# Front stages woven between expert units, on five engines, in a fused conv and mixture-of-experts block

## The chip, the cores and the metric

The kernel runs on one core of a Trainium2 chip. The metric is the device time of one execution in microseconds. Engines: TensorE (PE; its weight loads are PEld), VectorE (DVE), ScalarE (ACT), GpSimd (POOL) and SyncE (SP), which issues most DMAs. Each has a queue of its own that it works through in order; semaphores tie the queues together.

## The reference

`x` is 32 images of 64 channels by 16 x 16 pixels, fp32. Two residual branches follow one another:

```
v  = fake_quant(layernorm_over_channels(x, eps 1e-6))   # 16 neighbours share a power-of-two scale, E2M1 levels
x  = x + conv3x3(v, fake_quant(conv_w))                 # 64 -> 64 channels, padding 1
t  = tokens(x)                                          # 8192 tokens of 64 channels
h  = layernorm(t, eps 1e-5)
p  = softmax(h @ gate_w + gate_b)                       # 8 experts; the two largest p are kept, others 0
t  = t + sum_e p[:, e] * (gelu(h @ W1[e] + b1[e]) @ W2[e] + b2[e])      # all 8 experts are computed, hidden 128
```

## The kernel before

**Tiling.** Two images lie side by side on the 128 partitions (2 x 64 channels). The columns are 16 pairs x 256 pixels = 4096, cut into `NCH` = 8 chunks of `W` = 512. A chunk is also a block of 1024 tokens for the experts, in 8 groups of 128.

**Front stages**, for each chunk c: centring of x by a matmul with a centring matrix (`center_chunk`, L938), squares on ScalarE (`square`, L419), their sums on VectorE (`reduce_squares`, L615), a square root on ScalarE (`deviations`, L424) and its reciprocal on VectorE (`invert`, L621); `normalise` (L627); transposition of `xn` on TensorE (L951), copied out by ScalarE (`take_v`, L440); block maxima, exponents, bounds, magic numbers and bias on VectorE (L690 to L723), which quantise by adding and later subtracting a magic number, the subtraction on GpSimd into the padded `qpad` (`quantised`, L352); the convolution as 9 taps x 2 matmuls (`convolve`, L983); the residual; centring, squares and normalisation again for the second layernorm; high and low fp16 halves of the result (`high_half` L490 or L766, `low_half` L381), transposed on TensorE (`transpose_halves`, L1006) and copied to `xT`; logits on TensorE (L1020); shift, Exp on ScalarE, top two (`route_*`, L795 to L834) and the gates.

**Order.** All front stages of all eight chunks come first, chunk by chunk inside each stage; chunks 4 to 7 finish their halves and logits within the first expert block, and the routing of block c+2 lies between the units of block c on VectorE. The order is written out by hand in each engine's queue. The deviations are taken for several chunks at a time (`LN1_PARTS`, `LN2_PARTS`), because Sqrt, Exp and Gelu use three ScalarE tables: loads stand at L433, L507 (twice), L552 and L556.

**Expert unit** n = 8c + u (block c, expert u): `first_product` (L1048) makes 128 x 1024 hidden values in two PSUM banks from the fp16 halves `w_hi`, `w_lo`; one GELU on ScalarE (`gelus`, L539) writes them to a ring of 4; `second_product` (L1066) follows two units later (`G2_LAG`); `weigh` (L836) on VectorE adds b2 and multiplies by the gate; `add_unit` (L396) on GpSimd adds it to `x2`. The last unit's addition is VectorE's (L930).

**Gates.** VectorE writes `gate`, TensorE transposes it (`transpose_gates`, L1034), ScalarE copies it out (`take_gateT`, L509), SP sends the rows to DRAM and reads them back broadcast over 64 partitions (`spread_gates`, L264): 4 DMAs, experts 0 and 1 first (`GATE_PARTS`), then 2 to 7. SP also stores each finished block (`store`, L279).

**Weights.** The maximum of each expert's |W1| over all partitions comes from GpSimd's `partition_all_reduce` (L374), and gives the power-of-two factors of the fp16 split (`weight_powers`, L654). The gate's bias is spread by `partition_broadcast` (L347). The convolution's weights are quantised on GpSimd and VectorE (L332 to L344, L608).

The expert blocks 1 to 6 are loops over registers on ScalarE, VectorE, GpSimd and SP, and written out on TensorE.

```
for u in range(UNITS):
    first_product(c, u)
    if u >= G2_LAG:
        second_product(c, u - G2_LAG)
    elif not first:
        second_product(c - 1, u - G2_LAG + UNITS)
    if u == 1 and gates and not first:
        transpose_gates(c + 1)
```

## Time and profile before

| what | us |
|---|---|
| median of 3 runs | 216.54 (215.87 to 216.65) |
| profiled execution, its own time | 212.93 |
| span of that execution, first to last instruction | 211.1 |
| first expert product starts | 84.17 |
| block 1 starts | 109.13 |
| mean granted TensorE clock | 0.903 |

The span runs from the first instruction to the last; the own time has what lies around it. A group of instructions gives busy time, mean duration of one and, behind a second bar, the engine's idle time just before them with what ended it. In a timeline the bracket gives the idle time before the instruction and its releaser. Durations of operations that follow one another overlap by about 0.1 us, so three sums of 680 ns take 1.78 us.

### The profile page before, as it was taken

The page shows a single profiled execution, that of the slowest core. Times are in us where ns is not written, and L with a number is a line of the kernel's source. Part 1 is how long each engine was busy: PE and PEld are TensorE (multiplying, and loading weights), DVE is VectorE, ACT ScalarE, POOL GpSimd, SP SyncE. Part 2 cuts the span into 40 slices and gives each one's busy share as a digit, 9 for nine tenths or more (in the row PEclk, how much of TensorE's full clock was granted, in tenths as well). Part 3 has the DMA queues.
Part 4 walks back from the last instruction along what each step waited for, and adds up shares of the span by engine and source line. Part 5 has one row for each costly group of instructions (what it writes and reads, how often), then busy time and mean ns, then how long its engine had stood idle before and what let it go on. Part 6 is the DMA issues. An engine that isn't in the chain of part 4 may idle for free.

```text
span 211.1 us, 4571 instructions
## 1 busy us (share of the span) xinstructions
PE 168.3 (80%) x1475; PEld 86.8 (41%) x1475; DVE 142.7 (68%) x456; ACT 116.7 (55%) x153; POOL 124.1 (59%) x118
## 2 busy tenths in 40 slices
PE   3948304990079983979989999999999999999990
PEld 3937202560037672535424434344444443444430
DVE  0999999503994779974956947757568477444452
ACT  2538800133202784735697667667676676677750
POOL 7697006620097532604676776776776777777773
PEclk9996755698558997699999999999999999999999
DMA  6950000000000000396691693894966949959601
GB/s 194 304 82 0 0 2 0 3 3 0 0 0 3 0 3 0 90 206 121 162 202 43 172 203 104 195 222 123 215 137 162 206 119 208 213 136 210 156 3 50
DMA packets 16182, 22.44 MB, mean 106 GB/s; under 512 B 2203, under 2 KB 7971, under 8 KB 16163
## 3 DMA queue, kind: packets, MB, share of 16 engines
q1 hardware_dynamic: 16002, 22.04, 45.5%
q8 instruction: 12, 0.20, 0.4%
q10 hardware_dynamic: 160, 0.15, 0.3%
q14 instruction: 8, 0.06, 0.1%
HBM read 19.82 MB, written 2.36 MB: 105 GB/s over the span
## 4 chain that ended last, share of the span: by engine, by line
PE 62%; DVE 19%; issue 7%; ACT 5%; POOL 2%; DMA 2%; POOLq 1%; DVEq 1%; ACTq 0%
PE ps L1060 26%; PE ps L1077 24%; PE ps L988 8%; DVE ssum L618 3%; DVE xn L630 3%; DMA cw<-in_conv_w 2%; DVE gbc L693 1%; POOL qpad L355 1%; PE ps L1016 1%; ACT hl L493 1%; DVE topi L807 1%; PE ps L943 1%; ACT work L422 1%; DVE xn L716 1%; DVE xn L697 1%
## 5 line engine op out<-in xcount | busy, mean ns | idle before, releaser
L403 POOL TENSOR_TENSOR x<-x,y_sb 128x512 f32 (+1 forms) x63 | 80.3, 1274 | 38.0 <-DVE y_sb L846 35.1
L546 ACT ACTIVATE work<-ps,bias_sb,w_back 128x1024 f32<-128x1024 f32 x64 | 76.9, 1203 | 35.9 <-PE ps L1060 35.8
L846 DVE SCALAR_TENSOR_TENSOR y_sb<-ps,bias_sb,gbc 128x512 f32<-128x512 f32 x64 | 47.8, 748 | 39.6 <-PE ps L1077 34.3
L1077 PE MATMUL ps<-work,w_sb 128*64 128x512 f32 x256 | 65.5, 593 | 0.4 <-DVE y_sb L846 0.3
L1060 PE MATMUL ps<-xT,w_hi 128*64 128x512 f16 x256 | 39.4, 388 | 0.6 <-ACT work L546 0.6
L1060 PE MATMUL ps<-xT,w_lo 128*64 128x512 f16 x256 | 39.2, 387 | 0.0
L988 PE MATMUL ps<-qpad,cw_bd 128*64 128x512 bf16 x144 | 21.8, 463 | 21.2 <-POOL qpad L355 21.2
L1060 PEld LDWEIGHTS ps<-xT,w_hi 128*64 128x64 f16 x256 | 13.6, 111 | 32.5 <-issue 30.8
L1077 PEld LDWEIGHTS ps<-work,w_sb 128*64 128x64 f32 x256 | 17.9, 137 | 13.1 <-issue 1.3
L988 PEld LDWEIGHTS ps<-qpad,cw_bd 128*64 128x64 bf16 x144 | 10.0, 128 | 30.7 <-issue 14.5
L1060 PEld LDWEIGHTS ps<-xT,w_lo 128*64 128x64 f16 x256 | 14.8, 112 | 13.7 <-issue 1.0
L355 POOL TENSOR_TENSOR qpad<-work,xn 128x512 bf16<-128x512 f32 (+1 forms) x8 | 10.7, 1352 | 15.1 <-issue 7.8
L475 ACT ACTIVATE x<-ps 128x512 f32<-128x512 f32 x5 | 3.0, 597 | 26.9 <-PE ps L988 26.9
L382 POOL TENSOR_TENSOR hl<-xn,hl x8 | 9.2, 1161 | 12.9 <-DVE hl L769 9.0
L618 DVE TENSOR_REDUCE ssum<-work 128x8 f32<-128x512 f32 x16 | 10.6, 680 | 4.7 <-ACT work L422 4.7
L422 ACT ACTIVATE work<-ps 128x512 f32<-128x512 f32 x16 | 9.3, 596 | 5.1 <-PE ps L943 5.1
L943 PE MATMUL ps<-center,x_sb 128*64 128x128 f32 x128 | 8.7, 303 | 3.6 <-POOL stack_id L321 3.6
L943 PEld LDWEIGHTS ps<-center,x_sb 128*64 128x64 f32 x128 | 8.3, 156 | 3.8 <-POOL stack_id L321 3.6
L630 DVE TENSOR_TENSOR xn<-ps,rstd 128x512 f32<-128x512 f32 x14 | 9.2, 684 | 0.1
L958 PE MATMUL ps<-identf,xn 128*128 128x128 f32 x32 | 6.5, 365 | 3.3 <-DVE xn L630 3.3
L943 PE MATMUL ps<-center,x 128*64 128x128 f32 x128 | 8.9, 285 | 0.0
L807 DVE FIND_INDEX8 topi<-top,lcur 128x8 uint32<-128x8 f32 x64 | 8.9, 164 | 0.0
(106 smaller groups left out, 182.5 us busy)
## 6 DMA issues: line engine op xcount, KB each, us to landing
gbc<-gate_rows SPq DMA_DIRECT2D x16, 768.0 KB, 9.8
gbc<-gate_rows SPq DMA_DIRECT2D x16, 256.0 KB, 3.9
x_sb<-in_x SPq DMA_DIRECT2D x8, 256.0 KB, 4.8
out<-x SPq DMA_DIRECT2D x8, 256.0 KB, 9.9
w_raw<-in_W SPq DMA_DIRECT2D x2, 256.0 KB, 6.2
w_sb<-in_W SPq DMA_DIRECT2D x1, 256.0 KB
gate_rows<-gateT SPq DMA_DIRECT2D x8, 32.0 KB, 3.7
cw<-in_conv_w ACTq DMA_DIRECT2D x2, 72.0 KB, 3.7
```

The costliest lines, as they stand in the source:

```text
L355: pool.tensor_tensor(qpad[:, ds(2 * c, 2), 1:SIDE + 1, 1:SIDE + 1], work[:, ds(c * W, W)].rearrange("p (q h w) -> p q h w", q=2, h=SIDE), ...
L403: pool.tensor_tensor(x2[:, ds(c * W, W)], x2[:, ds(c * W, W)], y_sb[:, u % H_RING, :], ALU.add).then_inc(added, 1)
L422: act.activation(work[:, ds(c * W, W)], bank(c), ACT.Square).then_inc(squared, 1)
L546: act.activation(h_sb[:, u % H_RING, :], bank(H + 2 * (u % 2), 2 * W), ACT.Gelu, bias=b1_sb[:, u:u + 1], scale=w_back[:, u:u + 1]).then_in ...
L618: dve.tensor_reduce(ssum[:, ds(c, 1), :].rearrange("p z g -> p (z g)"), by_group(work[:, ds(c * W, W)]), AX.X, ALU.add).then_inc(summed, 1)
L630: dve.tensor_tensor(by_group(xn[:, ds(c * W, W)]), by_group(bank(c)), wide_groups(rstd, c), ALU.mult).then_inc(ready, 1)
L807: last = dve.max_index(topi[:, g, :], top[:, g, :], lcur[:, g, :])
L846: dve.scalar_tensor_tensor(y_sb[:, u % H_RING, :], bank(Y + u % 2), b2_sb[:, u:u + 1], gbc[:, slot, u, :], ALU.add, ALU.mult).then_inc(wei ...
L943: last = pe.matmul(ps[k * CH:(k + 1) * CH, col:col + 128], src[:, col + k * CH:col + (k + 1) * CH], center[:, :], start=True, stop=True)
L988: last = pe.matmul(ps[r * CH:(r + 1) * CH, c * W:(c + 1) * W], cw_bd[:, k, r, :], qpad[:, ds(2 * c, 2), k // 3:k // 3 + SIDE, k % 3:k % 3 ...
L1060: last = pe.matmul(ps[k * CH:(k + 1) * CH, at:at + W], w_half[:, u * HIDDEN + k * CH:u * HIDDEN + (k + 1) * CH], xT[:, ds(c * CTOK + r * W ...
L1077: last = pe.matmul(ps[r * CH:(r + 1) * CH, (Y + u % 2) * W:(Y + u % 2 + 1) * W], w2_sb[:, u, :], h_sb[:, u % H_RING, r * W:(r + 1) * W], s ...
```

## The change

- The front stages of chunks 2 to 7 are placed between the expert units of earlier blocks, on every engine. In block c, unit j: TensorE transposes xn of chunk c+2, centres c+3, makes the halves and logits of c+1, convolves c+2; the other engines accordingly. Everything is written out, with no loop over registers.
- GELU goes in halves of 512 columns over three single banks; the second product lags by four units, the hidden ring is 6; VectorE weighs unit n-5 and GpSimd adds n-6 while TensorE is at unit n. PSUM: banks 0 to 2 hidden, 3 and 4 outputs, one each for convolution and centring of x2, for the side work (logits, halves, gates), and for the front.
- ScalarE uses Gelu, Tanh, Square, Abs and Copy. Inverse deviations come from GpSimd's `pow`; Exp is built as ((1+t)/(1-t))^4 with t = tanh(z/8), the division on VectorE, both squarings on ScalarE.
- Quantisation: |v| scaled comes from ScalarE (Abs), `magic` is the maximum of it and the block's number.
- The logits are made from x2 with centred gate weights in fp32 and scaled by rstd afterwards, so they don't wait for the halves.
- The weight maxima go over partitions by a TensorE transposition and are spread by a matmul with ones; the gate bias is broadcast by DMA. The convolution's weights are quantised on VectorE alone, and copied into `cw_x` by ScalarE.
- `x_sb` of chunks 3 to 7 is loaded after the weights. The last two additions are VectorE's.

The core of the diff: the new queues' order, and what is new in them.

```diff
-H_RING = 4
-G2_LAG = 2
...
+NUNITS = UNITS * NCH
+H_RING = 6
+Y_RING = 4
+LAG = 4
...
+            spread_gates(0)
+            for c in range(1, NCH):
+                spread_gates(c)
+                store(c - 1)
             store(NCH - 1)
...
+            def inverse_deviation(c, k, summed, eps, inverted):
+                pool.wait_ge(summed, c + 1)
+                link(pool.tensor_scalar(var[:, k, c, :], ssum[:, k, c, :], 1.0 / CH, eps, ALU.mult, ALU.add))
+                pool.wait_ge(small_ready, 1)
+                pool.tensor_tensor(rstd[:, k, c, :], var[:, k, c, :], minus_half[:, :], ALU.pow).then_inc(inverted, 1)
...
+            low_half(0)
+            for c in range(NCH):
+                for j in range(UNITS):
+                    n = c * UNITS + j - LAG - 2
+                    if 0 <= n < NUNITS:
+                        add_unit(n)
+                    if j == 0 and c + 1 < NCH:
+                        rstd2_of(c + 1)
+                    if j == 4 and c + 1 < NCH:
+                        low_half(c + 1)
+                    if j == 5 and c + 2 < NCH:
+                        quantised(c + 2)
+                    if j == 7 and c + 3 < NCH:
+                        rstd1_of(c + 3)
+            for n in range(NUNITS - LAG - 2, NUNITS - 2):
+                add_unit(n)
...
+            def tanh_eighth(c):
+                act.wait_ge(z_ready, c + 1)
+                act.activation(th[:, :, :], zs[:, :, :], ACT.Tanh, scale=0.125).then_inc(tanh_ready, 1)
+            def fourth_power(c):
+                act.wait_ge(quarter_ready, c + 1)
+                act.activation(half_ex[:, :, :], quarter[:, :, :], ACT.Square).then_inc(act_link, 1)
+                act.wait_ge(act_link, c + 1)
+                act.activation(ex[:, :, :], half_ex[:, :, :], ACT.Square).then_inc(exp_ready, 1)
...
+            square2(0)
             high_half(0)
+            square2(1)
+            tanh_eighth(0)
+            fourth_power(0)
             take_xT(0)
+            for c in range(NCH):
+                for j in range(UNITS):
+                    gelu(c * UNITS + j, 0)
+                    gelu(c * UNITS + j, 1)
+                    if j == (1 if c == 0 else 0):
+                        take_gateT(c)
+                    if j == 0 and 1 <= c and c + 1 < NCH:
+                        square2(c + 1)
+                    if j == 2 and c + 2 < NCH:
+                        absolute(c + 2)
+                    if j == 3 and c + 1 < NCH:
+                        high_half(c + 1)
+                    if j == 4 and c + 1 < NCH:
+                        tanh_eighth(c + 1)
+                    if j == 6 and c + 1 < NCH:
+                        take_xT(c + 1)
+                    if j == 6 and c + 3 < NCH:
+                        square1(c + 3)
+                    if j == 7 and c + 1 < NCH:
+                        fourth_power(c + 1)
...
+            def block_bounds():
+                need("bmax")
+                mark("blow", dve.tensor_scalar(blow[:, :], bmax[:, :], AMAX_FLOOR * MAGIC_UP, BELOW_4_3 * 0.25,
+                                               ALU.max, ALU.mult))
+                need("blow")
+                mark("bmagic", dve.tensor_scalar(bmagic[:, :].bitcast(i32), blow[:, :].bitcast(i32),
+                                                 EXP_MASK, MANT_TOP, ALU.bitwise_and, ALU.bitwise_or))
             def magics(c):
+                if c >= 2:
+                    dve.wait_ge(q_ready, c - 1)
+                need("bmagic")
+                mark("magic", dve.tensor_tensor(blocks(magic[:, c % 2, :]), blocks(v_abs[:, c % 2, :]),
+                                                wide(bmagic[:, :], BLKS), ALU.max))
             def bias(c):
+                need("magic")
+                dve.tensor_tensor(biased[:, c % 2, :], bank(v_bank(c)), magic[:, c % 2, :],
                                   ALU.add).then_inc(biased_ready, 1)
...
+            conv_scales()
+            sum_squares1(0)
+            conv_scaled()
+            conv_levels()
+            normalise1(0)
+            sum_squares1(1)
+            conv_values()
             block_maxima(0)
+            block_bounds()
+            magics(0)
+            bias(0)
+            normalise1(1)
+            weight_maxima()
+            weight_diagonal()
             block_maxima(1)
+            block_bounds()
+            magics(1)
+            bias(1)
             weight_powers()
+            residual(0)
+            sum_squares1(2)
+            residual(1)
+            sum_squares2(0)
             weight_low_halves()
+            normalise2(0)
+            take_logits(0)
+            top_values(0)
+            top_indices()
+            exp_quarter(0)
+            sum_squares2(1)
+            select(0)
+            make_gates(0)
+            for c in range(NCH):
+                for j in range(UNITS):
+                    n = c * UNITS + j - LAG - 1
+                    if j == 7 and c + 2 < NCH:
+                        residual(c + 2)
+                    if n >= 0:
+                        weigh(n)
+                    if j == 0 and 1 <= c and c + 1 < NCH:
+                        sum_squares2(c + 1)
+                    if j == 1 and c + 2 < NCH:
+                        normalise1(c + 2)
+                    if j == 2 and c + 1 < NCH:
+                        normalise2(c + 1)
+                    if j == (3 if c == 0 else 2) and c + 1 < NCH:
+                        take_logits(c + 1)
+                    if j == 3 and c + 1 < NCH:
+                        top_values(c + 1)
+                    if j == 3 and c + 2 < NCH:
+                        block_maxima(c + 2)
+                    if j == 4 and c + 2 < NCH:
+                        block_bounds()
+                        magics(c + 2)
+                        bias(c + 2)
+                    if j == 5 and c + 1 < NCH:
+                        top_indices()
+                    if j == 6 and c + 3 < NCH:
+                        sum_squares1(c + 3)
+                    if j == 6 and c + 1 < NCH:
+                        exp_quarter(c + 1)
+                    if j == 7 and c + 1 < NCH:
+                        select(c + 1)
+                        make_gates(c + 1)
+            for n in range(NUNITS - LAG - 1, NUNITS):
+                weigh(n)
+            for n in range(NUNITS - 2, NUNITS):
...
+            def center1(c):
                 pe.wait_ge(x_in[c], 16)
+                if c == 2:
+                    pe.wait_ge(cwbd_ready, 1)
+                if c >= 3:
+                    pe.wait_ge(biased_ready, c)
+                center_chunk(c, x_sb, cen1_bank(c)).then_inc(cent1, 1)
...
+            def transpose_gates(c):
+                pe.wait_ge(gate_ready, c + 1)
+                pe.wait_ge(xT_ready, c + 1)
...
+            def first_product(n):
+                c, u = n // UNITS, n % UNITS
+                if u == 0:
+                    pe.wait_ge(xT_ready, c + 1)
+                if n == 0:
+                    pe.wait_ge(w_lo_ready, 1)
+                    pe.wait_ge(biased_ready, 2)
+                    pe.wait_ge(x2_ready, 2)
+                for r in range(2):
+                    m = 2 * n + r
+                    if m >= 3:
+                        pe.wait_ge(gelu_done, m - 2)
+                    at = H_BANKS[m % 3] * W
+                    for w_half in (w_hi, w_lo):
+                        for k in range(2):
+                            last = pe.matmul(ps[k * CH:(k + 1) * CH, at:at + W],
+                                             w_half[:, u * HIDDEN + k * CH:u * HIDDEN + (k + 1) * CH],
+                                             xT[:, c % 2, r * W:(r + 1) * W],
+                                             start=(w_half is w_hi), stop=(w_half is w_lo))
+                    last.then_inc(g1_done, 1)
...
+            def second_product(n):
+                u = n % UNITS
+                pe.wait_ge(gelu_done, 2 * n + 2)
+                if n >= 2:
+                    pe.wait_ge(weighted, n - 1)
...
+            center1(2)
+            convolve(0)
+            convolve(1)
+            center2(0)
+            logits(0)
+            center2(1)
+            transpose_halves(0)
             for c in range(NCH):
+                for j in range(UNITS):
+                    n = c * UNITS + j
+                    first_product(n)
+                    if j == (1 if c == 0 else 0):
+                        transpose_gates(c)
+                    if j == (2 if c == 0 else 1) and c + 1 < NCH:
+                        logits(c + 1)
+                    if j == 2 and c + 2 < NCH:
+                        transpose_xn(c + 2)
+                    if j == 5 and c + 3 < NCH:
+                        center1(c + 3)
+                    if j == 5 and c + 1 < NCH:
+                        transpose_halves(c + 1)
+                    if j == 6 and c + 2 < NCH:
+                        convolve(c + 2)
+                    if j == 7 and c + 2 < NCH:
+                        center2(c + 2)
+                    if n >= LAG:
+                        second_product(n - LAG)
+            for n in range(NUNITS - LAG, NUNITS):
+                second_product(n)
...
```

## Rows read from the trace of the kernel before

**Rows 1.** The page's part 1, busy time of each engine

```profile
PE 168.3 (80%) x1475; PEld 86.8 (41%) x1475; DVE 142.7 (68%) x456; ACT 116.7 (55%) x153; POOL 124.1 (59%) x118
```

**Rows 2.** Chain of waits: start, us, what; TensorE's products

```profile
84.17 1.85 PE ps L1060 x8
...
109.13 1.05 PE ps L1060 x8
...
148.76 0.86 PE ps L1077 x4
149.62 0.86 PE ps L1060 x8
```

**Rows 3.** Timeline at the weight maxima: start, us, engine, line, [idle before <-releaser]

```profile
50.62 0.17 DVE L657 TENSOR_SCALAR w_gmax<-w_gmax 128x9 f32<-128x9 f32 x1 [10.66 <-POOL w_gmax L374]
...
58.09 1.29 POOL L355 TENSOR_TENSOR qpad<-work,xn  x1 [7.50 <-issue]
```

**Rows 4.** Timeline of VectorE's first operations of 288 columns

```profile
5.51 0.45 DVE L590 TENSOR_REDUCE cw_max<-cw 128x18 f32<-128x288 f32 x1 [5.51 <-DMA cw<-in_conv_w]
...
8.05 0.46 DVE L598 TENSOR_TENSOR gbc<-cw,cw_inv 128x288 f32<-128x288 f32 x1
```

**Rows 5.** Chain of waits, two VectorE pieces, and the page's group of the weighing

```profile
11.14 1.78 DVE ssum L618 x3
...
80.04 1.18 DVE topi L807 x9
...
L846 DVE SCALAR_TENSOR_TENSOR y_sb<-ps,bias_sb,gbc 128x512 f32<-128x512 f32 x64 | 47.8, 748 | 39.6 <-PE ps L1077 34.3
```

**Rows 6.** Chain of waits, convolution and centring on TensorE

```profile
34.77 8.99 PE ps L988 x54
43.75 0.87 PE ps L943 x16
44.63 2.04 PE ps L988 x18
```

**Rows 7.** Stretch 24 to 28 us: us, PE busy, granted clock, DMA share, GB/s

```profile
24.00:28.00 4.00, 1.46 (x13) 0.50 0.00 0
```

**Rows 8.** Groups of ScalarE: out<-in xcount | busy us, mean ns | idle before

```profile
L546 ACT ACTIVATE work<-ps,bias_sb,w_back 128x1024 f32<-128x1024 f32 x64 | 76.9, 1203 | 35.9 <-PE ps L1060 35.8
...
L422 ACT ACTIVATE work<-ps 128x512 f32<-128x512 f32 x16 | 9.3, 596 | 5.1 <-PE ps L943 5.1
...
L500 ACT ACTIVATE xT<-ps 128x1024 f16<-128x1024 f16 x4 | 4.0, 1022 | 0.0
...
L552 ACT ACT_TABLE_LOAD x1 | 1.3, 1283 | 0.0
```

**Rows 9.** Group of GpSimd's additions, from the page

```profile
L403 POOL TENSOR_TENSOR x<-x,y_sb 128x512 f32 (+1 forms) x63 | 80.3, 1274 | 38.0 <-DVE y_sb L846 35.1
```

**Rows 10.** Timelines and group (110 to 200 us) of the gate multiplication beside GpSimd

```profile
119.10 1.30 POOL L403 TENSOR_TENSOR x<-x,y_sb 128x512 f32 x1 [0.17 <-POOL x L403]
...
119.30 1.23 DVE L833 TENSOR_TENSOR gate<-picked,rsum 128x64 f32<-128x64 f32 x1
...
162.64 0.28 DVE L833 TENSOR_TENSOR gate<-picked,rsum 128x64 f32<-128x64 f32 x1
...
L833 DVE TENSOR_TENSOR gate<-picked,rsum 128x64 f32<-128x64 f32 x5 | 4.0, 797 | 0.4 <-DVE picked L829 0.3
```

**Rows 11.** Timeline of the first gates: issue to DRAM's way back, first and third weighing

```profile
86.50 2.63 SPq L276 DMA_DIRECT2D gbc<-gate_rows  x4
...
93.94 0.74 DVE L846 SCALAR_TENSOR_TENSOR y_sb<-ps,bias_sb,gbc 128x512 f32<-128x512 f32 x1
...
99.85 0.75 DVE L846 SCALAR_TENSOR_TENSOR y_sb<-ps,bias_sb,gbc 128x512 f32<-128x512 f32 x1 [2.23 <-DMA gbc<-gate_rows]
```

**Rows 12.** Timeline of the end

```profile
206.42 1.26 POOL L403 TENSOR_TENSOR x<-x,y_sb 128x512 f32<-128x512 f32 x1 [0.17 <-POOL x L403]
...
208.55 0.39 SPq L282 DMA_DIRECT2D out<-x  x1
```

More of the change, by code:

```diff
@@ L453, in _, with square1 @@
-            take_v(0)
-            take_v(1)
-            normalise(NCH - 2)
-            take_v(2)
-            normalise(NCH - 1)
-            for c in range(3, NCH - 1):
-                take_v(c)
-            act.wait_ge(bT_ready, 1)
-            act.activation(bias_sb[:, :], ps[:, BT:BT + 2 * EXPERTS], ACT.Copy).then_inc(bias_ready, 1)
+            act.wait_ge(small_ready, 1)
+            act.activation(th[:, 0, 0:1], minus_half[:, 0:1], ACT.Gelu)
+            def square1(c):
+                act.wait_ge(cent1, c + 1)
+                if c >= 2:
+                    act.wait_ge(ss1, c - 1)
+                act.activation(squares[:, 0, c % 2, :], bank(cen1_bank(c)), ACT.Square).then_inc(sq1, 1)
@@ new lines, in _ @@
+            square1(0)
+            square1(1)
+            absolute(0)
+            act.wait_ge(misc_done, 1)
+            act.activation(bias_sb[:, :], ps[:, BT:BT + 2 * EXPERTS], ACT.Copy)
+            act.activation(gwc[:, :], ps[:, GWC:GWC + 2 * EXPERTS], ACT.Copy).then_inc(misc_ready, 1)
+            act.wait_ge(cwq_ready, 1)
+            act.wait_ge(cwx_zero, 1)
+            for half in range(2):
+                lanes = slice(half * CH, (half + 1) * CH)
+                for r in range(2):
+                    last = act.activation(cw_x[lanes, :, r, half, :],
+                                          cw_q[lanes, :].rearrange("p (i k) -> p k i", k=TAPS), ACT.Copy)
@@ L552, in _ @@
-            act.activation(std[:, 0, 0:1], eps1[:, 0:1], ACT.Gelu)
-            gelus(0, gates_after=3)
-            exponentials(2)
-            act.activation(std[:, 0, 0:1], eps1[:, 0:1], ACT.Gelu)
-            with act.Fori(1, NCH - 1) as c:
-                gelus(c)
-            gelus(NCH - 1, gates_after=None)
+            last.then_inc(cwbd_ready, 1)
+            square1(2)
+            act.wait_ge(w_inv_ready, 1)
+            for e in range(EXPERTS):
+                cols = slice(e * HIDDEN, (e + 1) * HIDDEN)
+                last = act.activation(w_hi[:, cols], w_raw[:, cols], ACT.Copy, scale=w_inv[:, e:e + 1])
@@ new lines, in top_values, with top_indices @@
+            def top_values(c):
+                need("logit")
+                for g in range(GROUPS):
+                    last = dve.max(top[:, g, :], logit[:, g, :])
+                mark("top", last)
+                need("top")
+                dve.tensor_tensor(zs[:, :, :], logit[:, :, :], wide_e(top[:, :, 0:1]), ALU.subtract).then_inc(z_ready, 1)
+            def top_indices():
+                need("top")
+                for g in range(GROUPS):
+                    last = dve.max_index(topi[:, g, :], top[:, g, :], logit[:, g, :])
+                mark("topi", last)
```

1150 lines of the change are left out of this document (447 added, 703 removed).

## The prediction

> **What bounds the kernel now.** I read the page's busy shares first. TensorE is busy for 80% of the span and nothing else is above 68% [rows 1], but that is an average over two stages. From the first expert product at 84 us on, the chain of waits is TensorE alone: 0.86 us for the two halves of a first product and 0.86 us for a second product, so 1.72 us for each of 64 expert units [rows 2]. Before 84 us no engine is the bound. The clearest holes are made by GpSimd's cross-partition operation for the weight maxima: VectorE waits 10.66 us for it, and GpSimd's next operation starts only 7.50 us after it for a cause that the profile calls issue [rows 3]. So the last two thirds are at TensorE's rate, and the first third is a pipeline with holes. The change attacks the second.
>
> **What leaves.** The cross-partition operations, four of the five table loads (1.283 us each [rows 8]), and the staging of all eight blocks ahead of block 0. Only blocks 0 and 1 are staged first; blocks 2 to 7 go between units.
>
> **The new prologue.** VectorE starts at 5.5 us when the convolution's weights have landed [rows 4]. Its queue then holds, up to the weight factors: eleven operations of 512 columns that follow one another every 0.59 us (1.78 us for three [rows 5]), 6.5 us; eleven of 288 columns at 0.45 to 0.46 us [rows 4], 5.0 us; the weight maxima over 1024 columns, 1.2 us by the same pace; and some eighteen tiny dependent ones, 0.2 us each (0.17 [rows 3] and a wait), 3.6 us. With two round trips to TensorE (1.0 us, estimate) this ends at 22.8 us. The convolution of chunk 0 waits for its weights, which ScalarE copies out after one more 512-column operation; my count of that queue gives 20.7 us, then centring of chunk 2. TensorE's work there is thin, and in the like place before it had a granted clock of 0.50, which is 1.2 GHz [rows 7]. There 54 matmuls took 8.99 us, while 18 at the full clock took 2.04 us [rows 6]: the first chunk takes about 4.1 us, the second 2.1 us. So conv(0) runs 22.5 to 26.6, conv(1) to 28.7, centring to 29.6. Square, sum, the weights' low halves (2.1 us as an estimate, eight times 128 columns), the normalisation, both fp16 halves, their transposition, and ScalarE's queue (which holds the exponential's two squarings ahead of the copy of xT, so VectorE's eight index searches, 1.18 us [rows 5], are in it) add 10 us. **First product at about 39.7 us**, 44.5 us earlier.
>
> **Block 0.** Its gates leave ScalarE at about 44.4 us. Before, the spread to 128 partitions was issued at 86.50; the first two experts could be weighed at 93.94 (7.4 us on) and the others at 99.85 (13.3 us on) [rows 11]. With two microseconds (estimate) for the rows' trip to DRAM, the new times are 53.8 and 59.7 us. TensorE may be two second products ahead of VectorE's weighing, so this, not TensorE, paces block 0: after weigh(0) VectorE has an index search, weigh(1), one sum and the exponential ahead of residual(2), done at 58.4; centring of x2 follows (0.87 us [rows 6]), then a second product. Block 0 ends at 60.2 us, and the first gates of block 1 cost 0.6 us more. Here is the work that the moved spread no longer has in front of it as cover: before, the same wait cost VectorE only 2.23 us [rows 11].
>
> **A full block, 1 to 4.** TensorE has 8 x 1.72 = 13.8 us of products, centring twice 1.74, transposition of xn 0.87 (same size), convolution 2.04, and the halves (0.5), logits (0.6) and gates (0.3) as estimates from those shapes: 19.9 us. The others: ScalarE's GELU is 1.203 us for 1024 columns against 0.596 for a plain 512 and 1.022 for a plain 1024 [rows 8], so about 0.2 us is fixed in it; in halves it is 2 x 0.75 = 1.5 us, 12.0 us for eight, plus 4 us of squares and copies: 16. GpSimd: eight additions at 1.274 us [rows 9] and two others of that size, 12.8 us, and two powers. VectorE: eight weighings (0.748 us each and 0.65 apart, estimate [rows 5]) 5.2, eight moved 512-column operations 4.8, routing 5.3: 15.3. So TensorE stays the fullest, but all queues are in order, and I walked one block (j is the unit's place in it). Two holes stand out. At j=5 the centring of chunk c+3 waits for bias(c+2), behind the maxima, bounds and magic of j=3 and 4 on VectorE: 0.4 us. At j=6 ScalarE does both GELU halves (2.15 us after TensorE starts the unit), the copy of xT (0.9), then square1(c+3); VectorE's sum waits for that, the exponential (0.85) stands behind it, residual(c+2) behind that, and the centring at j=7 waits for the residual, 1.1 us late. 19.9 + 1.5 = **21.4 us**.
>
> **What the trace has no row for.** The power on GpSimd: between 0.2 us (a tiny operation) and 7.5 us (if it stalled as the cross-partition one did [rows 3]); nearest is the elementwise kind, and I take 0.3. The normalisation that needs it has 1.2 us of slack, so up to 1.5 us is free. The other is how often VectorE is held up by GpSimd. The trace has it: the gate multiplication of 64 columns takes 1.23 us when an addition on GpSimd began 0.20 us earlier, but 0.28 us in another block, and 797 ns as the mean of five [rows 10]. So the mean excess of this one, the worst of the routing's operations, was 0.52 us; for an average one I take 0.2 us. Two of the new ones, bounds and magic, stand on the path to bias: +0.4 us, hence **21.8 us**. The ends are 19.9 (holes closed by slack that I overlooked) and 24.0 (walked with every such operation waiting out a 1.274 us addition).
>
> The trace shows VectorE waiting for a whole GpSimd instruction, not sharing with it. The Trainium skill, SBUF — State Buffer, section Who interferes with whom, states this as a lock between a GpSimd operation and a VectorE operation with two SBUF inputs or in a two-port mode. It speaks against this change: `magic` now has both inputs in SBUF and its two bounds are one-source SBUF operations, and all stand beside additions that formerly ran almost alone. By it the price would be up to one addition for each, which is the 24.0; by the mean row it is 21.8.
>
> **Sum.** 60.2 + 0.6 + 4 x 21.8 + 20.0 (block 5, no chunk to centre) + 15.5 (block 6: halves, logits and gates only) + 14.4 (block 7) + 3.45 (four late second products) = 201.4 us. Then GpSimd's additions, 1.44 us apart, lag the 0.86 us pitch of the last products: the last two are VectorE's, and with the store's 2.55 us to the end [rows 12] the tail is 5.6 us. Span 207.0 us, 4.1 below the 211.1 of the profiled execution, whose own time is 212.93. That execution stands 3.6 us below the median of the runs shown, so I carry the difference over: 216.54 - 4.1 = **212.4 us**. In short: block 0 ends 49 us sooner (109.1 before [rows 2]) and the span is only 4 us shorter, because blocks 1 to 5 carry 6 us of staging each and 2 us of holes, block 6 the rest, and two more second products come at the end.
>
> **Rivals.**
> 1. *The weave is tight*, full blocks at 19.9 us and block 5 at 19. For it: no engine but TensorE is above 80% in a block. Against: the in-order chain at j=6. 4 x 1.9 + 1 = 8.6 less: 203.8 us. Chance 0.24.
> 2. *VectorE and GpSimd in lock-step* (slower). Place: zs, bounds and magic at j=3 and 4, where GpSimd has adds queued back to back. Full blocks at 24.0 and block 5 at 21.3: 10.1 more, 222.5 us. It decides once a full block takes over 23.1 us. For it: the single 1.23 us [rows 10]. Against: the mean of five, and that GpSimd runs dry while VectorE waits. Chance 0.22.
> 3. *It doesn't do what it says*: tanh and GELU need different tables. Then two loads a block, 2.6 us on ScalarE against about 0.8 us of slack: 1.8 x 7 = 12.6 more, 225 us. No row shows either function's table beside the other. Chance 0.03.
> 4. *The prologue wins less*: 4 us later by a chain that I missed, within 0.5% of before. Chance 0.05.
>
> The Trainium skill, ScalarE: Activation LUTs, section Table sets: the hidden batching unit, lists tanh with the exp and sigmoid sets and names for gelu's set nothing else. By it rival 3 would hold. No row of this case shows it.
>
> **Numbers.** The forecast has 0.46, with its own range 208 to 217 (prologue 2 us, hole 0.6 us a block either way). About 1.1 us, 0.5%, is what a measurement can tell from no change: of the 0.46, 0.42 lie below that, 0.02 within, 0.02 above. Faster 0.42 + 0.24 = 0.66; same 0.02 + 0.05 = 0.07 plus a little of rival 2, 0.09; slower the rest, 0.25. The range 201 to 223 runs from below rival 1 to past rival 2 and leaves out rival 3 and the tails.
>
> **What would show it.** First product near 40 us; first weighing near 54 and the third near 60, each released by the DMA; TensorE idle at j=5 and j=7 for the centring, released by VectorE; blocks 1 to 4 near 21.8 us apart; one table load; `magic` and bounds mostly under 0.9 us. Wrong if the clock sags in the woven blocks, if blocks are outside 20 to 24 us, if the power takes over 1.5 us, or if the first product is later than 43 us.

## The result and the profile after

The changed kernel is slower: 1.080 times the time of the kernel before, 95% interval 1.071 to 1.089. The profiled execution took 231.12 us with a span of 229.2 (212.93 and 211.1 before); the median of ten runs was 236.1 us against 215.68, and the ratio is smaller than theirs because it leaves out executions in a slower state of the chip (seven of the changed kernel's twelve). I had forecast 212.4 us and a range from 201 to 223.

Of the page of the changed kernel, the busy times (part 1), TensorE's row of part 2 (tenths in 40 slices) and the engines' shares of the chain that ended last (part 4):

```profile
PE 173.9 (76%) x1480; PEld 89.5 (39%) x1480; DVE 159.4 (70%) x485; ACT 129.4 (56%) x218; POOL 134.6 (59%) x136
...
PE   3538945997595989588985989498987997569960
...
DVE 22%; DMA 20%; POOL 17%; PE 15%; issue 13%; ACT 7%; SPq 2%; POOLq 1%; ACTq 0%; DVEq 0%
```

TensorE is busy for a smaller share of a longer span than before (76% against 80% [rows 1]), and in the blocks 1 to 4 its row has a hole every four or five slices, once in each block. The chain of waits, which from 109 us on was nearly TensorE alone [rows 2], now passes through every engine.

The transposition of a block's gates stands right behind the block's first product from block 1 on, so it marks the blocks. TensorE's timeline of the changed kernel (start, us, engine, line, [idle before <-releaser]), blocks 1 to 7:

```profile
60.56 0.30 PE L882 MATMUL ps<-identf,gate 128*64 128x128 f32 x1 [2.75 <-DVE gate L718]
...
84.60 0.30 PE L882 MATMUL ps<-identf,gate 128*64 128x128 f32 x1
...
109.16 0.30 PE L882 MATMUL ps<-identf,gate 128*64 128x128 f32 x1
...
135.38 0.30 PE L882 MATMUL ps<-identf,gate 128*64 128x128 f32 x1
...
159.95 0.30 PE L882 MATMUL ps<-identf,gate 128*64 128x128 f32 x1
...
181.30 0.30 PE L882 MATMUL ps<-identf,gate 128*64 128x128 f32 x1
...
202.73 0.42 PE L882 MATMUL ps<-identf,gate 128*64 128x128 f32 x1 [4.46 <-DVE gate L718]
```

| stretch | forecast | measured | difference |
|---|---|---|---|
| start to the gates of block 1 | 61.7 | 60.6 | -1.1 |
| blocks 1 to 4 | 87.2 | 99.4 | +12.2 |
| block 5 | 20.0 | 21.4 | +1.4 |
| block 6 | 15.5 | 21.4 | +5.9 |
| rest of block 7 to the last product (223.7) | 17.0 | 21.0 | +4.0 |
| tail | 5.6 | 5.5 | -0.1 |

(The forecasts are the prediction's terms, moved to the gates by 0.9 us for block 1's first product and 0.6 us for its gates.) So the prologue and the tail kept their promise, and every stretch between them cost more. Three of the four full blocks took 24.0 to 24.6 us, the third 26.2.

Where in a block? TensorE's waits in the changed kernel (us in total, times, longest):

```profile
PE ps L814 <- DVE biased L654: 12.9, 4, 3.4
PE ps L882 <- DVE gate L718: 7.2, 2, 4.5
PE ps L814 <- DVE x L659: 5.3, 5, 1.2
```

The first is the hole at j=5, where the centring waits for the bias: 3.2 us a block (12.9 in four), where I had 0.4 and another 0.4. The third is the hole at j=7: 1.06 us (5.3 in five), where the walk said 1.1. Next the timeline of the changed kernel in one block, VectorE on the way to that bias, and then GpSimd beside it:

```profile
116.50 1.18 DVE L680 TENSOR_TENSOR zs<-logit,top 128x64 f32<-128x64 f32 x1
117.60 0.67 DVE L635 TENSOR_REDUCE bmax<-v_abs 128x32 f32<-128x512 f32 x1
...
118.86 0.20 DVE L639 TENSOR_SCALAR blow<-bmax 128x32 f32<-128x32 f32 x1
119.10 1.08 DVE L642 TENSOR_SCALAR bmagic<-blow 128x32 int32<-128x32 int32 x1
120.28 1.62 DVE L649 TENSOR_TENSOR magic<-v_abs,bmagic 128x512 f32<-128x512 f32 x1
```

```profile
111.86 1.65 POOL L320 TENSOR_TENSOR rstd<-var,minus_half 128x8 f32<-128x8 f32 x1
113.48 5.54 POOL L347 TENSOR_TENSOR x<-x,y_sb 128x512 f32<-128x512 f32 x4
118.98 1.16 POOL L337 TENSOR_TENSOR hl<-xn,hl 128x512 f16<-128x512 f32 x1
120.09 1.26 POOL L347 TENSOR_TENSOR x<-x,y_sb 128x512 f32<-128x512 f32 x1
```

`zs` begins inside the third of the four additions (5.54 us together, one every 1.4 us) and ends where it ends, `bmagic` (the second bound) starts as the low half does and ends with it, `magic` begins 0.2 us into the next addition and ends 0.5 us behind it. Alone they take 0.23, 0.19 and 0.69 us (seen in the runs below), 1.1 us together; here it is 3.9. It is the pattern of [rows 10], but in every full block, because GpSimd isn't idle from 111.9 to 121.4 us: it computes a power for 1.65 us and then works off four additions in a row, the low half and one more. In block 1 `zs` was held up less (0.66 us in all).

The gates' path at the two ends of the run. First the third weighing of block 0 in the changed kernel's timeline, then its chain of waits over blocks 6 and 7:

```profile
57.53 0.75 DVE L732 SCALAR_TENSOR_TENSOR y_sb<-ps,bias_sb,gbc 128x512 f32<-128x512 f32 x1 [2.59 <-DMA gbc<-gate_rows]
```

```profile
182.32 0.27 ACT gateT L433
...
182.61 1.79 DMA gate_rows<-gateT
...
186.34 13.29 DMA gbc<-gate_rows
...
199.71 0.75 DVE y_sb L732
...
202.40 0.28 DVE gate L718
...
203.49 1.79 DMA gate_rows<-gateT
...
207.21 11.61 DMA gbc<-gate_rows
...
218.90 0.76 DVE y_sb L732
```

From ScalarE's copy of a block's gates to the weighing of its third expert it is 17.4 us: the rows to DRAM, three issues at 0.6 us, and 13.3 us until six experts' rows are there. A full block is long enough to hide that. Blocks 6 and 7, with little but products, are not, and on VectorE the gates of block 7 are made behind that third weighing of block 6, so the two trips follow one another.

### The profile page after: what moved, and what is told of

It reads as the page before. It is cut to its first block, busy times and chain, and to the rows that moved or that the text cites. A ratio compares the mean times of both kernels' runs of the same rounds, so it can differ in the third digit from the quotient of the medians.

```text
span 229.2 us, 4350 instructions
## 1 busy us (share of the span) xinstructions
PE 173.9 (76%) x1480; PEld 89.5 (39%) x1480; DVE 159.4 (70%) x485; ACT 129.4 (56%) x218; POOL 134.6 (59%) x136
## 4 chain that ended last, share of the span: by engine, by line
DVE 22%; DMA 20%; POOL 17%; PE 15%; issue 13%; ACT 7%; SPq 2%; POOLq 1%; ACTq 0%; DVEq 0%
DMA gbc<-gate_rows 16%; POOL x L347 13%; DVE y_sb L732 4%; PE ps L814 4%; PE ps L842 4%; PE ps L915 3%; DMA gate_rows<-gateT 3%; POOL rstd L320 3%; DVE magic L649 3%; ACT h_sb L442 3%; PE ps L900 3%; SPq L270 2%; ACT xT L417 2%; DVE bmagic L642 2%; DMA cw<-in_conv_w 2%
## 5 line engine op out<-in xcount | busy, mean ns | idle before, releaser
L442 ACT ACTIVATE h_sb<-ps,bias_sb,w_back 128x512 f32<-128x512 f32 x128 | 92.6, 775 | 59.4 <-PE ps L900 59.4
L347 POOL TENSOR_TENSOR x<-x,y_sb 128x512 f32<-128x512 f32 x62 | 79.4, 1280 | 29.2 <-DVE y_sb L732 25.8
L915 PE MATMUL ps<-h_sb,w_sb 128*64 128x512 f32 x256 | 68.4, 614 | 2.4 <-DVE y_sb L732 2.3
L900 PE MATMUL ps<-xT,w_hi 128*64 128x512 f16 x256 | 51.3, 391 | 2.6 <-ACT xT L417 2.5
L900 PE MATMUL ps<-xT,w_lo 128*64 128x512 f16 x256 | 51.0, 389 | 0.0
L320 POOL TENSOR_TENSOR rstd<-var,minus_half 128x8 f32<-128x8 f32 x16 | 26.4, 1652 | 1.3
L814 PE MATMUL ps<-center,x_sb 128*64 128x128 f32 x128 | 11.1, 332 | 16.5 <-DVE biased L654 12.9
L915 PEld LDWEIGHTS ps<-h_sb,w_sb 128*64 128x64 f32 x256 | 16.4, 139 | 12.0 <-issue 5.4
L330 POOL TENSOR_TENSOR qpad<-biased,magic 128x512 bf16<-128x512 f32 x8 | 10.2, 1278 | 11.9 <-DVE biased L654 11.9
L611 DVE TENSOR_REDUCE ssum<-squares 128x8 f32<-128x512 f32 x8 | 5.5, 684 | 11.1 <-ACT squares L391 11.1
L649 DVE TENSOR_TENSOR magic<-v_abs,bmagic 128x512 f32<-128x512 f32 x8 | 10.2, 1278 | 0.7
L615 DVE TENSOR_REDUCE ssum<-squares 128x8 f32<-128x512 f32 x8 | 5.5, 686 | 7.1 <-ACT squares L403 7.1
```

The source lines that it names most:

```text
L320: pool.tensor_tensor(rstd[:, k, c, :], var[:, k, c, :], minus_half[:, :], ALU.pow).then_inc(inverted, 1)
L330: pool.tensor_tensor(qpad[:, 2 * c:2 * c + 2, 1:SIDE + 1, 1:SIDE + 1], biased[:, c % 2, :].rearrange("p (q h w) -> p q h w", q=2, h=SIDE), ...
L347: pool.tensor_tensor(x2[:, c * W:(c + 1) * W], x2[:, c * W:(c + 1) * W], y_sb[:, n % Y_RING, :], ALU.add).then_inc(added, 1)
L442: act.activation(h_sb[:, n % H_RING, r * W:(r + 1) * W], bank(H_BANKS[m % 3]), ACT.Gelu, bias=b1_sb[:, u:u + 1], scale=w_back[:, u:u + 1]) ...
L611: dve.tensor_reduce(ssum[:, 0, c, :], by_group(squares[:, 0, c % 2, :]), AX.X, ALU.add).then_inc(ss1, 1)
L649: mark("magic", dve.tensor_tensor(blocks(magic[:, c % 2, :]), blocks(v_abs[:, c % 2, :]), wide(bmagic[:, :], BLKS), ALU.max))
```

## The experiments

Theory L: VectorE is held up by GpSimd's instructions at the hole of j=5. Rival Q: the order in the queues costs it, whoever holds whom up. The expectations name a third, theory G: it is GpSimd's backlog, made by the power, that puts four additions in a row beside VectorE's short operations. A full block is read as the distance between the first weighings of successive blocks, from block 1 to block 5, four distances; in the changed kernel they are 24.6, 24.6, 26.2 and 24.6 us. The first four edits start from the changed kernel. An edit whose time is given as a ratio was run four times, the others once, and their blocks, which mostly repeat within a run to 0.1 us where the clock holds, say more than their spans.

**A cheap operation for the power** (leaves out the inverse deviations):

```diff
-                pool.tensor_tensor(rstd[:, k, c, :], var[:, k, c, :], minus_half[:, :], ALU.pow).then_inc(inverted, 1)
+                pool.tensor_tensor(rstd[:, k, c, :], var[:, k, c, :], minus_half[:, :], ALU.mult).then_inc(inverted, 1)
```

> The power on GpSimd (1.65 us, 16 times) becomes a multiplication; the inverse deviations are left out by that. Theory G (GpSimd's backlog: the power and the wait for its sum put four additions in a row where VectorE's bounds and magic come): a full block falls by the power twice or nearly, from 24.55 to about 22 us, and TensorE's wait for bias from 3.4 to about 1 us a block. Rival L (only the hold-up of single VectorE operations by whatever addition runs beside them): magic stays at about 1.28 us as a mean, the block falls by under 1 us, bounds and zs are as slow as before.

Span 226.4 us. Blocks took 23.8, 25.1, 23.8 and 23.8 us; the wait for the bias fell only from 12.9 to 9.9 us in four. Neither G nor L held as put. VectorE's groups of this run, blocks 1 to 5:

```profile
L642 DVE TENSOR_SCALAR bmagic<-blow 128x32 int32<-128x32 int32 x5 | 6.3, 1251 | 0.2
...
L649 DVE TENSOR_TENSOR magic<-v_abs,bmagic 128x512 f32<-128x512 f32 x5 | 3.5, 692 | 0.5
```

In the changed kernel the same groups have means of 1079 and 1630 ns. One hold-up of the three is gone (magic), the other two stay: `zs` (1094 ns, 1078 in the changed kernel) and the second bound, a little longer. GpSimd's backlog by the power is worth about 0.8 us a block, not 2.5. Of what the blocks gained, the span kept 2.8 us only, because the first weighing of block 1 came 3.2 us later (76.7 against 73.4); the last run explains most of that.

**Additions of 64 columns** (leaves out the rest of the sum):

```diff
-                pool.tensor_tensor(x2[:, c * W:(c + 1) * W], x2[:, c * W:(c + 1) * W], y_sb[:, n % Y_RING, :],
+                pool.tensor_tensor(x2[:, c * W:c * W + 64], x2[:, c * W:c * W + 64], y_sb[:, n % Y_RING, 0:64],
```

> GpSimd's additions take 64 of 512 columns (the rest of the sum is left out). Theories G and L both expect short VectorE operations again: zs under 0.3 us, second bound 0.2, magic 0.69, wait for bias under 0.5 us, full block about 21.4 us (my walk without any hold-up). If the block stays over 23 us, the loss is in neither, but in the order of the queues (rival Q).

Span 215.2 us, a full block 22.4 us all four times: 2.2 us a block, against the changed kernel's 24.6, are the additions' doing. But it is 1.0 above my walk, and TensorE's wait for the bias is still 1.35 us where the walk had 0.4. Magic took 693 ns and the second bound 245 as means of five, so they ran nearly free; the first bound, at 931, did not. The timeline of one block of this run:

```profile
93.07 1.16 POOL L337 TENSOR_TENSOR hl<-xn,hl 128x512 f16<-128x512 f32 x1 [1.31 <-ACT hl L409]
93.34 0.93 DVE L639 TENSOR_SCALAR blow<-bmax 128x32 f32<-128x32 f32 x1
```

It stands beside GpSimd's low half, which the edit left as it was, and ends with it, 0.75 us longer than alone (0.18). So up to 0.75 us of the missing 1.0 is again a hold-up, and this run doesn't say how much of it is rival Q's.

**A memset in place of each addition** (leaves out the sum):

```diff
+        junk = sb("junk", [128, 1424])
...
-                pool.tensor_tensor(x2[:, c * W:(c + 1) * W], x2[:, c * W:(c + 1) * W], y_sb[:, n % Y_RING, :],
-                                   ALU.add).then_inc(added, 1)
+                pool.memset(junk[:, :], 0.0).then_inc(added, 1)
```

> Each addition becomes a memset of 1424 columns of a scratch tile, of about the same 1.27 us (the sum is left out). GpSimd's queue is as long as before, but these operations read nothing. Theory L: magic falls to 0.69 us and zs to 0.23 us, the block to about 21.5 us as with narrow adds. Theory G: GpSimd is as late as before, but what suffers is only what waits for GpSimd itself; block about 24 us. If the one-source bounds stay near 1.1 us while magic and zs fall, the two kinds are held up by different things.

Span 228.7 us, blocks 24.8 to 26.4 us, where theory L had 21.5. GpSimd and VectorE in the timeline of one block of this run:

```profile
88.84 5.49 POOL L348 MEMSET junk<- 128x1424 f32 x4
...
91.74 0.23 DVE L680 TENSOR_TENSOR zs<-logit,top 128x64 f32<-128x64 f32 x1
91.89 0.68 DVE L635 TENSOR_REDUCE bmax<-v_abs 128x32 f32<-128x512 f32 x1
...
93.14 1.23 DVE L639 TENSOR_SCALAR blow<-bmax 128x32 f32<-128x32 f32 x1
...
94.29 1.16 POOL L338 TENSOR_TENSOR hl<-xn,hl 128x512 f16<-128x512 f32 x1
94.40 2.31 DVE L642 TENSOR_SCALAR bmagic<-blow 128x32 int32<-128x32 int32 x1
95.39 1.29 POOL L348 MEMSET junk<- 128x1424 f32 x1
```

`zs`, with two SBUF inputs, runs through in 0.23 us beside memsets of 1.3 us (four in 5.49, one every 1.4), and magic took 0.69 behind them. The bounds, with one SBUF input and an SBUF output, wait for either kind: 1.23 us for the first beside a memset, and 2.31 us for the second, which waits out the low half and then the memset behind it. The block maxima (`bmax`, a reduction from SBUF to SBUF) are not held up: 0.68 us inside a memset. So there are two kinds of hold-up, as the last clause of the expectation allowed. The Trainium skill, SBUF — State Buffer, section Who interferes with whom, states both: two SBUF inputs contend with a GpSimd instruction that reads SBUF and not with one that only writes it, a one-source operation in a two-port mode with either. The trace agrees, by `zs` and by the bounds; that the bounds run in such a mode no view shows. The block got no shorter because the bounds took over what `zs` and magic gave back.

**The magic number through PSUM** (nothing left out):

```diff
+            def magic_of(c):
+                at = SIDE_BANK * W + 320
+                return bmagic[:, :] if c < 2 else ps[:, at:at + BLKS]
...
-                mark("bmagic", dve.tensor_scalar(bmagic[:, :].bitcast(i32), blow[:, :].bitcast(i32),
+                mark("bmagic", dve.tensor_scalar(magic_of(c).bitcast(i32), blow[:, :].bitcast(i32),
...
-                                                wide(bmagic[:, :], BLKS), ALU.max))
+                                                wide(magic_of(c), BLKS), ALU.max))
```

(and the transposition of the halves waits for the bias that was read from there)

> Nothing is left out: the block's magic number goes through PSUM for chunks 2 to 7, so that the second bound and magic have one SBUF operand each. Theory L: magic 0.69 us and the second bound under 0.25 us in the woven blocks, TensorE's wait for bias 3.4 - 0.9 - 0.95 = about 1.6 us, a full block 22.7 us, the run 229 - 5 x 1.85 = about 220 us. Theory G: VectorE's gain is lost at its next meeting with GpSimd, block above 24 us and the run within 1%.

1.023 times the time before, interval 1.014 to 1.033; span 216.1 us; full blocks 22.7 us, all four, as theory L said. Its timeline, GpSimd and VectorE in one block:

```profile
92.48 0.21 DVE L643 TENSOR_SCALAR blow<-bmax 128x32 f32<-128x32 f32 x1
92.61 1.15 POOL L337 TENSOR_TENSOR hl<-xn,hl 128x512 f16<-128x512 f32 x1
...
92.72 0.19 DVE L646 TENSOR_SCALAR ps<-blow 128x32 int32<-128x32 int32 x1
93.02 0.69 DVE L653 TENSOR_TENSOR magic<-v_abs,ps 128x512 f32<-128x512 f32 x1
```

The second bound and magic run in 0.19 and 0.69 us in the middle of GpSimd's low half, which in the changed kernel stopped the one for 0.9 us. One operand moved to PSUM in each took 13.1 us off the span of the profiled execution: 1.8 ahead of the first weighing of block 1, 9.0 in the four blocks (1.8 each, and 1.7 for a fall of the clock that this kernel doesn't have, see below), 2.3 behind them. Another execution of this kernel has a span of 218.6 us, so part of the 13.1 may be scatter; the 1.8 us is the same in every block.

**Bias first**, on top of it:

```diff
-                    if j == 3 and c + 1 < NCH:
-                        top_values(c + 1)
                     if j == 3 and c + 2 < NCH:
                         block_maxima(c + 2)
-                    if j == 4 and c + 2 < NCH:
                         block_bounds(c + 2)
                         magics(c + 2)
+                    if j == 4 and c + 2 < NCH:
                         bias(c + 2)
+                    if j == 4 and c + 1 < NCH:
+                        top_values(c + 1)
...
-                    if j == 4 and c + 1 < NCH:
+                    if j == 5 and c + 1 < NCH:
                         tanh_eighth(c + 1)
```

> On top of the magic number in PSUM: VectorE does maxima, bounds, magic and bias of chunk c+2 ahead of the routing's maxima of c+1, and ScalarE's tanh moves one unit later. Theory L+Q (what is left of the wait for bias is the order: zs, held up 1.18 us by an addition, and eight maxima stand ahead of it): the wait for bias, 1.4 us a block, goes to under 0.3 us, full block 22.73 to about 21.5 us. Rival: the wait turns into a later tanh or a later residual and the block stays within 0.4 us of 22.7.

Full blocks 22.6, 21.8, 21.9 and 21.8 us, wait for the bias 2.5 us in four (5.6 before the edit). The span moved little, to 215.0 from 216.1: the first weighing of block 1 came 1.7 us later than without the edit (73.3 against 71.6), with TensorE waiting 5.7 us for gates in four places (4.2 in two) and then, from 62 to 64 us, at a granted clock of 0.50, which the run without the edit doesn't have. It is a single execution.

**Residual first**, on top of that:

```diff
-                    if j == 6 and c + 3 < NCH:
-                        sum_squares1(c + 3)
                     if j == 6 and c + 1 < NCH:
                         exp_quarter(c + 1)
+                    if j == 7 and c + 3 < NCH:
+                        sum_squares1(c + 3)
```

> On top of that, the sum of squares of chunk c+3 goes behind the residual on VectorE. TensorE's wait for x2 at j=7 (about 1.0 us a block; my walk had 1.1) should go to under 0.2 us, full block about 20.5 us. If the block doesn't move, the walk's second hole was covered by another wait (the gates at j=0).

Full block 20.6 us; the wait for the residual's x (5.3 us in five before this edit) is no longer among TensorE's seven largest, which end at 2.5 us. Span 209.5 us.

**Order only**: both reorders, magic number in SBUF.

> The changed kernel with both reorders on VectorE (bias first, residual first; tanh one unit later), the magic number still in SBUF and the gates in two parts. If the two causes of a full block's 24.55 us are separate, the order alone takes away what it took on top of the magic number in PSUM (22.73 to 20.55): about 22.4 us, span near 218. If the order alone reaches 21 us, the hold-up by GpSimd cost only because it stood in a late place; if it stays over 23.5 us, the hold-up decides.

Full block 21.5 us, span 214.4. The order alone takes 3.1 us off the 24.6, PSUM on top 0.9. Put in first, PSUM was worth 1.8 and the order behind it 2.2. So the causes overlap, and what a hold-up costs depends on where in the order it stands. With the order alone `zs` stands behind the bias, and two operations ahead of it are held up instead of three: the first bound (1.25 us) and magic (1.62), while the second bound, right behind the first, takes 0.18. The expected 22.4 (separate causes) was wrong, and 21 wasn't reached either.

**Three gate parts**, from the changed kernel:

```diff
-GATE_PARTS = ((0, 2), (2, 8))
+GATE_PARTS = ((0, 2), (2, 4), (4, 8))
```

> The changed kernel with the gates' spread in three parts (experts 0-1, 2-3, 4-7) and nothing else. Theory T (blocks 0, 6 and 7 are paced by the trip of the gates, as the third weighing of a block waits for a transfer of six experts): the third weighing of block 0 comes about 6 us sooner, at 51 to 52 us, and blocks 6 and 7 gain 5 us each; the three together up to 15 us, less what another wait takes: span 229 to 215-220. Rival: block 7's gates are late for the routing itself, and the transfers share one rate; under 4 us.

Span 221.6 us. The third weighing of block 0 starts at 55.4 us instead of 57.5 and no longer waits for the transfer: VectorE's own queue holds it. Blocks 0 to 5 don't gain: block 1 starts 1.6 us earlier and loses that again in full blocks of 26.0 and 26.2 us (the clock, see below), and block 5 starts at 173.2 us (173.4 before the edit). Blocks 6 and 7 gain 6.8 us together: the last weighing starts at 216.7 instead of 223.8. The expectation had 9 to 14 us for the span, which gained 7.6. It was too high in both places, with 10 us for blocks 6 and 7 and 6 us for the third weighing of block 0 (measured 2.1).

**All of it**, and the gates of block 7 ahead of block 6's third weighing:

```diff
+                    if j == 7 and c == NCH - 2:
+                        select(c + 1)
+                        make_gates(c + 1)
                     if n >= 0:
                         weigh(n)
```

> Both reorders, the magic number in PSUM, three gate parts, and in block 6 the gates of block 7 are made ahead of the third weighing. Nothing is left out. If the theories add up: five full blocks near 20.6 us (20 us less than the changed kernel over five), 10 us less at the gates: span about 200 us, faster than the kernel before by 5% or more. If the holes cover for one another: 208 us and equal to the kernel before.

202.37 us (202.17 to 202.69), **0.935 times the time before**, interval 0.925 to 0.944; span 200.4 us. Nothing is left out. From its page the busy times and TensorE's row, and then VectorE's timeline:

```profile
PE 169.1 (84%) x1480; PEld 90.7 (45%) x1480; DVE 152.7 (76%) x485; ACT 129.7 (65%) x218; POOL 134.1 (67%) x136
...
PE   2626945799799899989998999899989997969990
```

```profile
84.89 1.23 DVE L643 TENSOR_SCALAR blow<-bmax 128x32 f32<-128x32 f32 x1
86.16 0.19 DVE L646 TENSOR_SCALAR ps<-blow 128x32 int32<-128x32 int32 x1
86.46 0.69 DVE L653 TENSOR_TENSOR magic<-v_abs,ps 128x512 f32<-128x512 f32 x1
```

The holes of blocks 1 to 4 in TensorE's row are gone; a full block is 20.6 us against the 19.9 of my sum. The first bound is held up now (1.23 us), for less harm: the wait for the bias is 0.8 us a block.

**The same with the magic number in SBUF:**

> The fastest version so far (span 200.4) with the magic number back in SBUF: both inputs of magic and both ends of the second bound in SBUF. By the theory of the hold-up magic and the second bound wait for additions again; 0 to 1.9 us a block over five: span 201 to 210. Below 201.5 the order had already taken the price away.

206.20 us, 0.965 (0.955 to 0.976); blocks 21.5 us. Magic took 1614 ns and the wait for the bias 1.7 us a block instead of 0.8. So PSUM is worth 0.9 us a block also here.

**The same as the fastest with a cheap operation for the power** (leaves out the inverse deviations):

> The fastest version with the power on GpSimd replaced by a multiplication (the inverse deviations are left out by that). 1.65 against about 0.2 us, 16 times: if GpSimd's power still stands in a path, up to 2 x 1.4 us a block and about 3 us at the prologue, span 200.4 to 186-195; if the slack of its two users covers it in the blocks, only the prologue moves, 198 to 200.

Blocks 20.6 us, as with the power: slack covers it. But the span rose by 1.2 us to 201.6, against every expectation, and beyond the 200.4 to 200.9 of the fastest kernel's four executions. VectorE and GpSimd in this run's prologue:

```profile
8.45 1.35 POOL L353 MEMSET qpad<- 128x256 bf16 x1
8.59 2.53 DVE L544 TENSOR_SCALAR cw_halves<-cw_a 128x288 f32<-128x288 f32 x1
9.41 1.50 POOL L354 MEMSET qpad<- 128x256 bf16 x1
```

With the power gone, GpSimd's memsets of the border start 1.4 us earlier, under VectorE's one-source comparisons, and one of these takes 2.53 us instead of 0.30. The first weighing of block 1 came 2.4 us later than in the fastest kernel (71.7 against 69.3), and 1.2 us of that were made up behind it. The path to it is visible: the comparison ahead of it takes 0.74 us instead of 0.31, VectorE starts the first normalisation at 12.6 us instead of 9.8, TensorE waits 4.9 us for that xn instead of 2.0, and the first product comes 2.8 us later (39.2 against 36.5). The first run with the cheap power has the same two durations, 0.74 and 2.53 us, and that is most of what it lost ahead of its blocks.

## Why the prediction was wrong

- **First product at 39.7 us**: right, 37.4 measured. VectorE's weight factors were ready at 22.4 us (forecast 22.8), but the convolution didn't have to wait so long: the centring of chunk 2 ahead of it began at 19.0 us, not 20.7, and the convolution at 20.9, not 22.5. My count had eleven operations of 288 columns; there are thirteen, 0.2 to 0.5 us apart, in the same 5 us.
- **Block 0 paced by the gates' spread**: right. Third weighing forecast 59.7, measured 57.5, released by the DMA. The gates left ScalarE at 41.1 us instead of 44.4, and the trip took 1.1 us longer than forecast: the rows' way to DRAM was 3.4 us here, where I had estimated 2.
- **Full block 21.8 us**: wrong, and this is the step that failed. Two terms. *"For an average one I take 0.2 us"*: the mean of the old block, where additions were all that GpSimd did, is no price for a block in which GpSimd has a queue. The held-up operations waited 0.95 (`zs`), 0.89 (second bound) and 0.93 us (magic), one behind the other, and all three were on the path to the bias, not two. Narrow additions gave back 2.2 us a block and PSUM for two of the three operations 1.8. *The walk's 21.4 us*: 22.4 by the run with narrow additions, the missing 1.0 being at the same hole, up to 0.75 of it the first bound beside the low half.
- **Rival 2** named the place and gave 24.0 us a block. It was the right mechanism and got 0.22. The rule of the Trainium skill, SBUF — State Buffer, section Who interferes with whom, which I weighed against the mean row, named the price that the blocks then had. It was short in the blocks by 0.6 and in the span by the next point.
- **Blocks 6 and 7 as products only** (15.5 and 14.4): wrong by 9.9 us together, and in no rival. This is the second step that failed. I had counted the spread as block 0's problem and not asked what hides it once the blocks get short. Three gate parts gave back 6.8 us. How much the order of block 7's gates adds was only run together with the rest.
- **The power at 0.3 us**: 1.65 us, so five times that. Its place in a full block was worth 0.8 us in the changed kernel, and nothing in the fastest.
- **The hole at j=7**: right, 1.06 against 1.1 us, and it closed when the residual went first.
- **One table load**: right. Rival 3 falls, and what the Trainium skill lists for gelu's table (ScalarE: Activation LUTs, Table sets: the hidden batching unit) doesn't hold here: one load stands in the groups of ScalarE for the whole run, with Tanh and Gelu in every block.
- **The clock**: block 3 of the changed kernel took 26.2 us, 1.7 more than its neighbours, and the prediction had no term for that. TensorE was idle there for most of 2.8 us, in the hole of j=5, and then had granted clocks of 0.74 and 0.63, so 1.2 GHz for part of the time.

ScalarE's table load among the groups of the changed kernel, and then TensorE in stretches of its block 3 (us, busy, granted clock, DMA share, GB/s):

```profile
L385 ACT ACT_TABLE_LOAD x1 | 1.3, 1283 | 1.9 <-issue 1.9
```

```profile
120.00:122.80 2.80, 0.03 (x2) 1.00 1.07 226
122.80:124.70 1.90, 1.90 (x34) 0.74 0.83 200
124.70:128.00 3.30, 3.30 (x18) 0.63 0.07 20
```

Read in stretches of 2 us from the hole at the bias of block 1 on to block 5, the clock fell below 0.9 in the changed kernel and in the runs with the cheap power, the memsets and the three gate parts, all four with holes of 2.3 to 3.7 us there, and in none of the other eight, whose holes there are 1.7 us at most. It fell at another hole too, where TensorE waits for the gates of block 1 at about 60 us: in the runs with the first cheap power (hole of 2.8 us), the narrow additions (2.8), the bias first (2.5) and the order only (4.2), but not in the changed kernel (2.8) nor with the residual first (3.7). The stretch of the run with the bias first:

```profile
62.00:64.00 2.00, 2.00 (x24) 0.50 0.08 18
```

So closing a hole can save a fall of the clock too, but not every hole has one. **Open** is why only some of the like holes are followed by it; where it comes it adds 1.4 to 1.7 us to a full block.

## What to carry to other kernels

Interleaving stages removes a prologue, and puts every short VectorE operation beside GpSimd's long ones: price each elementwise operation that has two SBUF inputs, or one SBUF input and an SBUF output, at a whole GpSimd instruction wherever GpSimd has a queue, or give it a PSUM operand (0.9 to 1.8 us a block here). The reduction `bmax` needed no such price, 0.68 us in every block. Then walk one block with those prices and put first in each queue what TensorE waits for next. And for everything that a long block hides (here the gates' 17 us trip through DRAM), ask what hides it in the first and last blocks.

## What I had not expected of the hardware

- A power of 8 columns on GpSimd takes 1.65 us, longer than an addition of 512 columns (1.28 us). GpSimd's group in the changed kernel:

```profile
L320 POOL TENSOR_TENSOR rstd<-var,minus_half 128x8 f32<-128x8 f32 x16 | 26.4, 1652 | 1.3
```

- One short one-source VectorE operation can be held up by two GpSimd instructions in a row: the second bound took 2.31 us beside the low half and a memset (1.16 and 1.29 us), a comparison in the prologue 2.53 us beside two memsets (1.35 and 1.50 us). The two-input `zs` beside such memsets took 0.23 us.
- Taking work off GpSimd can lengthen the run: the cheap power in the fastest kernel made its span 1.2 us longer.
